# A two-layer attention and gate kernel: first stage in another order, gate spread over the first attention units, second attention's scores on 64 rows

## Chip, cores and metric

The kernel runs on all 8 cores of one Trainium2 chip, each core on its own part of the output and without exchange between them. The metric is the device time in microseconds of the slowest core. A core has a matrix engine (PE, whose weight loads are shown apart as PEld), a vector engine (DVE), a scalar engine (ACT), GpSimd (POOL) and SyncE (SP), which issues most DMAs. Each engine executes its own list of instructions in order; semaphores tie the lists together.

## What is computed

Two layers over x of shape (2, 1024, 512), each of them x + attention(layernorm(x)) * silu(ffn(layernorm(x))). Cut to what matters:

```python
# layer 0: 32 query heads and 8 key heads of 128, rope, keys nearer than 128 positions masked OUT
s = softmax(where(|i-j| < 128, -inf, q k^T / sqrt(128))) v @ Wo.T
# layer 0 gate
query = xn @ Wq.T;  top 8 of 128 slots by (query Wr^T)(keys Wr^T)^T + log_rel
aux   = softmax(query . sel_keys) @ sel_values @ Wvd.T @ Wvu.T
u     = clip(0.5 * log1p(var) / mean(log1p(var)) + 2.5 * sigmoid(gelu(xn @ Wu1.T + bu1) @ Wu2.T + bu2), 0, 5)
gate  = sigmoid(w1 * clip((u - .5) / 1.5, 0, 1) + bias), zero below 0.05
x     = x + s * silu(xn + gate * aux)
# layer 1: 32 query heads and 8 key heads of 16, rope, causal; ffn = x W^T + bias + low-rank update
x     = x + attn1(xn) * silu(ffn1(xn))
```

## The kernel before

A core takes one of the two batches for layer 0 as a whole (1024 tokens, 8 tiles of 128) and a quarter of its tokens for layer 1. Nearly every product is made in three passes (`hilo`: low x high, high x low, high x high, in fp32r), so each operand is split into a high and a low part by two engines: ACT writes the high part (`xT_hi`, `q_hi`, `k_hi`, `w_hi`), DVE or POOL the rest (`xT_lo`, `q_rest`, `k_lo`, `split_lo`).

**First stage.** x is loaded in two halves, normalized on DVE (`var0`, `xn0`), transposed on PE (`transposed`, fp32) and split. PE then makes six "lumps" (`lump(0)` to `lump(5)`: a head's key or query projection for half the tokens, 12 matmuls of 512 columns each), which go on through ACT (`raw_copy`), a half swap by DMA (`swap`), three POOL operations (`rope`), ACT (`q_hi`) and POOL (`q_rest`). Between the lumps stands layer 0's gate: the router's queries and scores, its top 8 (DVE), the hidden layer z with a gelu, the layer 1 weights `weff` (W plus the low-rank update), the softmax's transposes, the learned score, a chain of small DVE operations that makes the gate, and eight `aux` matmuls whose results DVE adds to xn (`g0_lin`). All of it stands ahead of the first `scores`.

**First attention.** 256 units (8 key heads, 8 query tiles, 4 heads), t = 0 to 255; in each step t PE makes `scores(t)`, an output projection, half a product with v, at some steps a lump or `v_fills`, and `transposes(t-2)`. Each engine's loop over t is written by hand in the same step numbers. `G0_AT` places the second halves of the gate's silu (`g0_out`) on DVE in steps 0 to 2. Unit t needs the query half of its own head: units 0 to 3 need lumps 2 to 5.

**Second attention.** Projections of all keys and values and of the own queries (`kv_proj`, `own_proj`), the two ffn tiles (`own_ffn`, 12 matmuls each), then eight groups (one key head with four query heads), each of five steps. K and q are stacked as [high, high, low, ...] in 64 rows per head (`k_stack`, `q_stack`) and transposed (`stack_T`), two heads over one another in 128 rows. `qTa` and `qTb` have, for each head of a pair, a copy in which the other head's 64 rows are zero, so that a full 128-row matmul gives one head's scores. Per group, `q_scores` makes 12 matmuls of 512 columns (query on PSUM partitions), from which DVE takes each query's maximum (`maximum`); POOL puts the maximum into the stack (`max_rows`); `k_scores` makes the transposed scores, ACT their exponential (`exp1`), DVE the diagonal mask, and `pv1` the product with v in four column strips of 32. `q_scores` runs `Q_AHEAD` = 20 matmuls ahead.

```python
            def k_scores(n):
                ...
                for i, at in STEPS[u]:
                    for h in range(2):
                        heads = qTb[:, g % 2, h, :].rearrange("r (p n) -> r p n", p=2)
                        last = pe.matmul(psum[:, KM + 2 * (n % NKM) + h, at:at + 2 * own_from(i)], kT1[:, g % 3, i * P:(i + 1) * P],
                                         heads[:, :, OB * i:], start=True, stop=True)
```

Of the kernel before, what the change touches and what calls it, by code (L numbers as in the profile page):

```python
# [58 lines left out]
def build(nc, a, out):  # L59

    ctx = ExitStack()
    with ctx:
# [22 lines left out]
        cs1 = sbuf(ctx, "cs1", [P, NT, 2 * D1])  # L85
        xts = ExitStack()
# [7 lines left out]
        k_st = sbuf(ctx, "k_st", [P, NT, KV1, 2, HS], R)  # L94
        acc = sbuf(ctx, "acc", [P, NT, E])
# [9 lines left out]
        with phx:  # L105
# [14 lines left out]
            with pre:  # L120
                pr_keysT = sbuf(pre, "pr_keysT", [P, P])
                pr_wr = sbuf(pre, "pr_wr", [P, P])
                pr_wrT = sbuf(pre, "pr_wrT", [P, P])
                pr_rkT = sbuf(pre, "pr_rkT", [P, P])
                pr_avT = sbuf(pre, "pr_avT", [P, EC, P])
                pr_wvdT = sbuf(pre, "pr_wvdT", [P, EC, P])
                pr_wvuT = sbuf(pre, "pr_wvuT", [P, E])
                pr_avd = sbuf(pre, "pr_avd", [P, P])
                pr_x = sbuf(pre, "pr_x", [P, (NBATCH - 1) * NT, E])
                pr_mask_k = sbuf(pre, "pr_mask_k", [P, 2, P])  # L130
                pr_mask_q = sbuf(pre, "pr_mask_q", [P, 512])
# [17 lines left out]
            with pha:  # L149
# [5 lines left out]
                zt = sbuf(pha, "zt", [P, S])  # L155
                sc = sbuf(pha, "sc", [P, NT, P])
# [475 lines left out]
        def _(pool):  # L632
# [157 lines left out]
            for q in (qTa, qTb):  # L790
                pool.memset(q[:].bitcast(F), 0.0)
# [1163 lines left out]
```

## Time and profile before

| | |
|---|---|
| median of 3 runs | 1465.1 us (1464.68 to 1466.98) |
| the profiled execution's own time | 1464.09 us |
| its span on the slowest core (core 0) | 1462.3 us (8 cores: 1457.7 to 1462.3) |
| PE busy | 1409.2 us, 96% |
| PEld / DVE / ACT / POOL busy | 1237.8 / 989.6 / 1049.5 / 562.4 us |
| mean granted TensorE clock, core 0 | 0.991 |

The device time is the span plus 1.8 us around it. PE is busy in nearly all of the span, so the time is PE's work plus the places in which it waits or gets half its clock; these lie at the two ends. "Granted clock" is the share of the full clock that the chip let TensorE have: 1.00 is 2.4 GHz, 0.50 is 1.2 GHz. A busy matmul can still be a slow one, since the ends of matmuls are modelled: durations are best read from start to start.

### The profile page before, as it was taken

How to read it: one execution, taken by the hardware profiler on the slowest of the kernel's cores; microseconds unless marked ns; L12 is line 12 of the kernel's file. 1: busy time of each engine (PE TensorE's matmuls, PEld its weight loads, DVE VectorE, ACT ScalarE, POOL GpSimd, SP SyncE). 2: the span in 40 equal slices, each digit the busy share in tenths (PEclk: the TensorE clock that was granted, in tenths of full speed). 3: DMA queues.
4: the chain of work that ended last, by engine and by line, in shares of the span. 5: the costliest groups of instructions: out<-in, count | busy, mean ns of one | idle time of the engine just before them, and what ended most of it. 6: DMA issues, size and time to landing. Idle time of an engine off the chain costs nothing.

```text
span 1462.3 us, 25114 instructions; the slowest of 8 cores (1457.7 to 1462.3 us)
## 1 busy us (share of the span) xinstructions
PE 1409.2 (96%) x9376; PEld 1237.8 (85%) x9376; DVE 989.6 (68%) x1984; ACT 1049.5 (72%) x1839; POOL 562.4 (38%) x473
## 2 busy tenths in 40 slices
PE   4989999999999999999999999999999999999987
PEld 3668999999998998999999999998999999887554
DVE  5875667666756666666666676666566777877775
ACT  2557777877767877887677778777677878764664
POOL 2745442544325423543244325432453342644000
PEclk9999999999999999999999999999999999999899
DMA  8232110111102101210011001101111014101000
GB/s 272 57 111 77 40 27 15 52 43 30 30 23 59 37 15 23 58 44 23 23 51 44 23 23 51 44 23 31 36 51 34 19 30 136 60 1 52 2 1 15
DMA packets 34907, 65.31 MB, mean 45 GB/s; under 512 B 5346, under 2 KB 5988, under 8 KB 34404
## 3 DMA queue, kind: packets, MB, share of 16 engines
q1 hardware_dynamic: 34208, 62.99, 15.4%
q8 instruction: 76, 1.25, 0.3%
q10 hardware_dynamic: 580, 0.72, 0.2%
q14 instruction: 43, 0.35, 0.1%
HBM read 38.52 MB, written 3.67 MB: 29 GB/s over the span
## 4 chain that ended last, share of the span: by engine, by line
PE 84%; issue 8%; DVE 5%; ACT 2%; DMA 1%; DVEq 1%; POOLq 0%; POOL 0%; ACTq 0%
PE psum L358 25%; PE psum L360 24%; PE psum L359 24%; PE psum L959 9%; DVE stat L1645 1%; DMA xn<-in_x 1%; ACT pT_hi L1332 1%; ACT probs L1317 0%; PE psum L1155 0%; DVE pT_lo L1660 0%; PE psum L924 0%; DVE xn L1624 0%; DVE xT_lo L1495 0%; DVE kT_lo L1505 0%; PE psum L810 0%
## 5 line engine op out<-in xcount | busy, mean ns | idle before, releaser
L1660 DVE TENSOR_TENSOR pT_lo<-psum,pT_hi 128x512 fp32r<-128x512 f32 (+1 forms) x512 | 295.6, 619 | 213.7 <-ACT pT_hi L1332 205.1
L1324 ACT ACTIVATE probs<-probs,stat 128x896 f32<-128x896 f32 x256 | 268.0, 1047 | 106.8 <-DVE stat L1652 106.3
L1317 ACT ACTIVATE probs<-psum,stat 128x896 f32<-128x896 f32 x256 | 259.1, 1012 | 46.6 <-DVE stat L1645 46.6
L1645 DVE TENSOR_REDUCE stat<-psum 128x1 f32<-128x896 f32 x256 | 279.4, 1091 | 8.8
L1332 ACT ACTIVATE pT_hi<-psum 128x512 fp32r<-128x512 f32 (+1 forms) x512 | 249.7, 543 | 14.4 <-PE psum L959 11.6
L358 PE MATMUL psum<-pT_hi,v_lo 128*128 128x256 f32 x896 | 249.9, 279 | 4.8 <-issue 4.8
L360 PE MATMUL psum<-pT_hi,v_hi 128*128 128x256 f32 x896 | 250.2, 279 | 0.0
L359 PE MATMUL psum<-pT_lo,v_hi 128*128 128x256 f32 x896 | 249.2, 278 | 0.0
L681 POOL TENSOR_TENSOR qT_lo<-q_f,qT_hi 128x512 fp32r<-128x512 f32 x64 | 82.8, 1294 | 411.6 <-ACT qT_hi L1243 411.6
L358 PE MATMUL psum<-kT_hi,qT_lo 128*128 128x512 f32 (+1 forms) x512 | 204.4, 399 | 0.2 <-ACT probs L1317 0.2
L360 PE MATMUL psum<-kT_hi,qT_hi 128*128 128x512 f32 (+1 forms) x512 | 187.7, 367 | 0.0
L359 PE MATMUL psum<-kT_lo,qT_hi 128*128 128x512 f32 (+1 forms) x512 | 187.1, 365 | 0.0
L959 PE MATMUL psum<-ident_r,probs_r 128*128 128x128 f32 x1792 | 182.0, 242 | 0.3 <-DVE pT_lo L1660 0.2
L959 PEld LDWEIGHTS psum<-ident_r,probs_r 128*128 128x128 f32 x1792 | 173.2, 140 | 10.8 <-issue 1.0
L358 PEld LDWEIGHTS psum<-pT_hi,v_lo 128*128 128x128 f32 x896 | 168.2, 188 | 8.5 <-issue 5.9
L359 PEld LDWEIGHTS psum<-pT_lo,v_hi 128*128 128x128 f32 x896 | 168.2, 188 | 2.5
L360 PEld LDWEIGHTS psum<-pT_hi,v_hi 128*128 128x128 f32 x896 | 169.4, 189 | 0.0
L672 POOL TENSOR_TENSOR swp<-swp,sinT 128x512 f32<-128x512 f32 x80 | 104.8, 1310 | 41.7 <-DMA swp<-raw 41.7
L670 POOL TENSOR_TENSOR q_f<-raw,cosT 128x512 f32<-128x512 f32 x64 | 84.3, 1318 | 86.7 <-ACT raw L1236 82.0
L1667 DVE TENSOR_TENSOR oT_lo<-psum,oT_hi 128x256 fp32r<-128x256 f32 x128 | 54.3, 424 | 90.8 <-ACT oT_hi L1341 89.9
L359 PEld LDWEIGHTS psum<-kT_lo,qT_hi 128*128 128x128 f32 x512 | 96.5, 188 | 11.8 <-issue 0.2
L358 PEld LDWEIGHTS psum<-kT_hi,qT_lo 128*128 128x128 f32 x512 | 95.7, 187 | 11.7 <-issue 0.6
(226 smaller groups left out, 2732.6 us busy)
## 6 DMA issues: line engine op xcount, KB each, us to landing
swp<-raw SPq DMA_DIRECT2D x160, 128.0 KB, 2.3
w_st<-in_wq SPq DMA_DIRECT2D x32, 256.0 KB, 2.6
w_st<-in_wo SPq DMA_DIRECT2D x32, 256.0 KB, 2.6
xn<-in_x SPq DMA_DIRECT2D x2, 1024.0 KB, 11.1
w_st<-in_wk SPq DMA_DIRECT2D x8, 256.0 KB, 2.6
pr_x<-in_x SPq DMA_DIRECT2D x1, 2048.0 KB, 21.4
w_st<-in_wv SPq DMA_DIRECT2D x8, 256.0 KB, 2.6
g_scratch<-xn SPq DMA_DIRECT2D x1, 2048.0 KB, 8.2
```

The lines of the kernel that those rows point to most:

```text
L358: pe.matmul(dst, ll, rh, start=start, stop=False)
L359: pe.matmul(dst, lh, rl, start=False, stop=False)
L360: return pe.matmul(dst, lh, rh, start=False, stop=stop)
L670: pool.tensor_tensor(dst, raw[:], cosT[:, cols], ALU.mult).then_inc(s["cos_mul"], 1)
L672: pool.tensor_tensor(swp[:], swp[:], sinT[:, cols], ALU.mult).then_inc(s["rope_mul"], 1)
L681: pool.tensor_tensor(qT_lo[:, j, cols], q_f[:], qT_hi[:, j, cols].bitcast(F), ALU.subtract)\
L959: last = pe.matmul(psum[:, TA + i // 4, (i % 4) * P:(i % 4 + 1) * P].bitcast(R), probs_r[:, t % 3, i * P:(i + 1) * P], ident_r[:], start=T ...
L1317: act.activation(probs[:, t % 3, :], psum[:, 2 * (t % 2):2 * (t % 2) + 2, :] .rearrange("p a n -> p (a n)")[:, 0:KEYS], ACT.Exp, bias=stat ...
L1324: act.activation(probs[:, t % 3, :], probs[:, t % 3, :], ACT.Copy, scale=stat[:, 2, t % 4:t % 4 + 1])\
L1332: act.activation(pT_hi[:, (t // 2) % 2, 4 * k:4 * k + n, (t % 2) * P:(t % 2 + 1) * P], psum[:, TA + k, 0:n * P].rearrange("p (k n) -> p k ...
L1645: dve.tensor_reduce(stat[:, 0, t % 4:t % 4 + 1], psum[:, 2 * (t % 2):2 * (t % 2) + 2, :] .rearrange("p a n -> p (a n)")[:, 0:KEYS], AX.X, ...
L1660: dve.tensor_tensor(pT_lo[dst], psum[:, TA + k, 0:n * P].rearrange("p (k n) -> p k n", k=n), pT_hi[dst].bitcast(F), ALU.subtract).then_inc ...
```

## The change

1. **Loads.** x comes in four quarters (`XG` = 2 tiles each) with a statistics group each; the keys and router weights come first on ACT's queue and have a semaphore of their own (`key_loaded`); the other batch's x (`pr_x`), the masks and the layer 1 weights come later on SP's queue.
2. **Router weights** are multiplied before the first transpose of x, and copied out of PSUM by ACT.
3. **Transposes** of xn and of the softmax take fp32r operands over the same memory (`xn_r`, `sc_r`) and four PSUM banks instead of two.
4. **Engines.** POOL makes `wa_lo` (DVE did); ACT copies the query, `pr_avd`, `auxvu` and scales `pr_b` (DVE did).
5. **The gate after the first scores.** Lumps 4 and 5, two `weff`, the learned score and the eight `aux` now stand in attention steps 0 and 1 (`ffn_after`); ACT copies each `aux` to memory (`aux_sb`), and DVE's additions, ACT's tanh and DVE's products follow in steps 2 to 7 (`G0_LIN_AT`, `G0_TANH_AT`, `G0_AT`); the result is stored in two halves. Head 0's later lumps move to steps 3, 5, 7, 9, its wo items to 8, 8, 9, 9.
6. **Second attention.** Scores read only the 64 rows of their head; the zero halves, their POOL memsets and one of two ACT copies go. The ffn matmuls are spread between `q_scores` 4 to 11 in PSUM banks 0 and 1, `ffn_lin` between the maxima.

```diff
-                    out += [(1, "q", 0, 0, 1), (3, "q", 0, 1, 1), (6, "q", 0, 2, 1), (9, "q", 0, 3, 1)]
+                    out += [(3, "q", 0, 0, 1), (5, "q", 0, 1, 1), (7, "q", 0, 2, 1), (9, "q", 0, 3, 1)]
...
-        G0_AT = {0: (1, 2, 3), 1: (4, 5), 2: (6, 7)}
+        G0_LIN_AT = {2: (0, 1, 2), 3: (3, 4, 5), 4: (6, 7)}
+        G0_TANH_AT = {3: (0, 1, 2), 4: (3, 4), 5: (5, 6), 6: (7,)}
+        G0_AT = {4: (0,), 5: (1, 2, 3), 6: (4, 5), 7: (6, 7)}
+        G0_STORE_AT = {5: 0, 7: 1}
...
+            def ffn_after(t):      # PE
+
+                if t == 0:
+                    lump(4)
+                    weff(2)
+                    weff(3)
...
+                    for t in range(4):
+                        aux(t)
+                elif t == 1:
+                    pe.wait_ge(s["gelu_out"], 1)
+                    pe.wait_ge(s["half_norm_ready"], 1)
...
+                    last.then_inc(s["learned_psum"], 1)
+                    lump(5)
+                    for t in range(4, NT):
+                        aux(t)
...
-                pe.matmul(psum[:, q_bank(m), :], qTa[:, g % 2, h, p * OWN + t * P:p * OWN + (t + 1) * P],
-                          kT1[:, g % 3, 512 * kc:512 * kc + 512], start=True, stop=True).then_inc(s["qm_psum"], 1)
+                rows = slice(HS * h, HS * h + HS)
+                pe.matmul(psum[:, q_bank(m), :], qTa[rows, g % 2, p * OWN + t * P:p * OWN + (t + 1) * P],
+                          kT1[rows, g % 3, 512 * kc:512 * kc + 512], start=True, stop=True).then_inc(s["qm_psum"], 1)
...
-                        heads = qTb[:, g % 2, h, :].rearrange("r (p n) -> r p n", p=2)
+                        rows = slice(HS * h, HS * h + HS)
+                        heads = qTb[rows, g % 2, :].rearrange("r (p n) -> r p n", p=2)
...
             for m in range(Q_AHEAD):
+                if 4 <= m < 4 + OT * EC:
+                    own_ffn((m - 4) // EC, (m - 4) % EC)
                 q_scores(m)
...
+            def ffn_after(t):      # ACT
+
+                if t == 0:
+                    raw_copy(4)
+                    q_hi(3)
+                    for n in range(4):
+                        aux_copy(n)
+                elif t == 1:
+                    gate_tanh(0)
+                    raw_copy(5)
+                    aux_copy(4)
+                    aux_copy(5)
+                    gate_tanh(1)
+                    q_hi(4)
+                    aux_copy(6)
+                    aux_copy(7)
...
-                    for h in range(2):
-                        rows = slice(HS * h, HS * h + HS)
-                        last = act.activation((qTa if what == "T1" else qTb)[rows, g % 2, h, :], psum[rows, t_bank(n), 0:512], ACT.Copy)
+                    last = act.activation((qTa if what == "T1" else qTb)[:, g % 2, :], psum[:, t_bank(n), 0:512], ACT.Copy)
```

How the order moves. ACT, from the transposed softmax to the second unit's exponential, **before** (`raw<-psum` is `raw_copy`, `qT_hi<-q_f` is `q_hi`, `sma<-sma` a tanh of the gate, `probs,stat<-psum` the exponential of a unit):

```order
L1299 ACTIVATE eT<-psum 128x1024 [waits eT_psum]
L1236 ACTIVATE raw<-psum 128x512 [waits swapped,cos_mul,prep_psum]
L1243 ACTIVATE qT_hi<-q_f 128x512 [waits roped]
L1306 ACTIVATE sma<-sma 128x8 [waits gate_in,weff_stored]
L1306 ACTIVATE sma<-sma 128x8 [waits gate_in]
L1309 ACTIVATE ex_a<-xn 128x512 [waits g0_lin] x3
L1243 ACTIVATE qT_hi<-q_f 128x512 [waits roped]
L1309 ACTIVATE ex_a<-xn 128x512 [waits g0_lin] x5
L1317 ACTIVATE probs,stat<-psum,stat 128x896 [waits negmax_ready]
```

and in the **change**:

```order
L1415 ACTIVATE probs<-probs,stat 128x896 [waits recip_ready]
L1408 ACTIVATE probs,stat<-psum,stat 128x896 [waits negmax_ready]
L1378 ACTIVATE sma<-sma 128x8 [waits gate_in]
L1280 ACTIVATE raw<-psum 128x512 [waits swapped,cos_mul,prep_psum]
L1373 ACTIVATE aux_sb<-psum 128x512 [waits aux_psum] x2
L1378 ACTIVATE sma<-sma 128x8 [waits gate_in]
L1287 ACTIVATE qT_hi<-q_f 128x512 [waits roped]
L1373 ACTIVATE aux_sb<-psum 128x512 [waits aux_psum] x2
```

The last lump's `raw_copy` and the high part of unit 2's query now stand behind the second unit's exponential and, the latter, behind the gate's second tanh; before, both stood ahead of every exponential.

PE, where the second attention's first scores begin, **before** (`w_hi,xT_lo` and the like are an ffn tile's matmuls, `kT,qTa` is `q_scores`):

```order
L1099 MATMUL psum<-ident_r,k_st 128x128 x16
L358 MATMUL psum<-w_hi,xT_lo 128x512
...
L360 MATMUL psum<-w_hi,xT_hi 128x512
L1099 MATMUL psum<-ident_r,q_st 128x128 x8
L1118 MATMUL psum<-kT,qTa 128x512 x16
L1099 MATMUL psum<-ident_r,q_st 128x128 x4
```

and in the **change**:

```order
L1141 MATMUL psum<-ident_r,k_st 128x128 x16
L1141 MATMUL psum<-ident_r,q_st 128x128 x8
L1159 MATMUL psum<-kT,qTa 128x512 x4
L371 MATMUL psum<-w_hi,xT_lo 128x512
L372 MATMUL psum<-w_lo,xT_hi 128x512
L373 MATMUL psum<-w_hi,xT_hi 128x512
L1159 MATMUL psum<-kT,qTa 128x512
```

Three ffn matmuls now stand ahead of each of eight `q_scores`, and none ahead of the stacks' transposes.

## Rows read from the trace of the kernel before

**Rows 1.** Busy time by stretch (columns: stretch, length, each engine's busy time, clock, DMA)
```profile
15.00:48.40 33.40, 28.70 (x111) 22.60 (x111) 25.37 (x54) 11.52 (x20) 13.85 (x10) 0.90 0.70 230
48.40:92.30 43.90, 37.01 (x130) 23.86 (x129) 32.86 (x65) 20.28 (x38) 28.07 (x20) 0.92 0.20 60
112.00:1300.00 1188.00, 1183.59 (x7881) 1075.18 (x7879) 795.49 (x1490) 916.74 (x1618) 485.05 (x381) 1.00 0.15 39
1358.00:1438.00 80.00, 72.34 (x695) 47.05 (x697) 64.30 (x199) 52.64 (x77) 4.08 (x19) 0.98 0.00 1
```

**Rows 2.** The same view for shorter stretches: where the granted clock fell, and one group
```profile
33.40:40.00 6.60, 6.17 (x15) 4.82 (x16) 6.33 (x20) 0.00 (x0) 0.00 (x0) 0.50 0.85 268
87.50:91.30 3.80, 3.80 (x5) 1.64 (x6) 3.45 (x6) 3.61 (x6) 1.27 (x1) 0.55 0.00 0
1352.00:1358.00 6.00, 5.12 (x17) 2.88 (x17) 5.12 (x16) 1.78 (x3) 0.65 (x3) 0.50 0.01 3
1372.00:1384.00 12.00, 11.06 (x112) 7.20 (x111) 10.03 (x32) 8.20 (x12) 0.64 (x3) 1.00 0.00 1
```

**Rows 3.** Timeline of PE, 33 to 108 us (start, duration, line, tiles, [wait before])
```profile
33.83 0.80 PE L358 MATMUL psum<-xT_hi,wa_lo 128*128 128x512 f32 x1 [1.41 <-DVE xT_lo L1495]
...
42.33 0.38 PE L874 MATMUL psum<-pr_keysT,pr_wrT 128*128 128x128 f32 x2
...
44.96 3.62 PE L887 MATMUL psum<-router,queryT 128*128 128x256 f32 x16
48.22 0.58 PE L358 MATMUL psum<-xT_hi,wq_lo 128*128 128x512 f32 x1
...
87.50 5.40 PE L924 MATMUL psum<-auxvu,eT 128*128 128x512 f32 x8 [3.78 <-DVE xn L1630]
...
97.99 0.40 PE L358 MATMUL psum<-kT_hi,qT_lo 128*128 128x512 f32 x1
...
100.14 0.47 PE L358 MATMUL psum<-kT_hi,qT_lo 128*128 128x512 f32 x1 [0.23 <-ACT probs L1317]
...
107.74 0.36 PE L358 MATMUL psum<-wkv_hi,xT_lo 128*128 128x256 f32 x1 [1.36 <-ACT raw L1236]
```

**Rows 4.** Timeline of POOL and DVE in the same stage
```profile
79.79 1.26 POOL L681 TENSOR_TENSOR qT_lo<-q_f,qT_hi 128x512 fp32r<-128x512 f32 x1 [3.66 <-ACT qT_hi L1243]
...
81.20 1.26 POOL L670 TENSOR_TENSOR q_f<-raw,cosT 128x512 f32<-128x512 f32 x1
...
83.79 1.26 DVE L1608 TENSOR_SCALAR sma<-sma 128x8 f32<-128x8 f32 x1
```

**Rows 5.** Timeline of PE, POOL and ACT ahead of the second attention
```profile
1338.82 1.55 PE L1099 MATMUL psum<-ident_r,k_st 128*128 128x128 f32 x16 [0.51 <-POOL k_st L767]
...
1344.94 8.76 PE L1118 MATMUL psum<-kT,qTa 128*128 128x512 f32 x16 [0.94 <-ACT qTa L1426]
```
```profile
1339.43 1.29 POOL L774 TENSOR_TENSOR q_st<-q,q_st 128x512 fp32r<-128x512 f32 x1 [0.67 <-ACT q_st L1385]
```
```profile
1343.70 2.41 ACT L1426 ACTIVATE qTa<-psum 64x512 fp32r<-64x512 f32 x4 [2.25 <-PE psum L1099]
```

**Rows 6.** Timeline of PE in one group of the second attention
```profile
1372.49 0.63 PE L1118 MATMUL psum<-kT,qTa 128*128 128x512 f32 x2
1372.96 0.46 PE L1099 MATMUL psum<-ident_r,q_st 128*128 128x128 f32 x4
1373.35 0.64 PE L1144 MATMUL psum<-p,v_st 128*32 128x256 f32 x8
1373.92 0.61 PE L1130 MATMUL psum<-qTb,kT 128*128 128x384 f32 x2
1374.37 0.62 PE L1118 MATMUL psum<-kT,qTa 128*128 128x512 f32 x2
```

**Rows 7.** DVE in two groups (1372 to 1396.8), and the maxima's last step in all eight
```profile
L1807 DVE CUSTOM_DVE_ANT_0 junk<-psum,mask_q 128x512 bf16<-128x512 f32 x16 | 10.4, 688 | 4.0 <-PE psum L1118 4.0
```
```profile
L1814 DVE TENSOR_TENSOR nm<-nm x8: 161/162/164, 1352.9 to 1437.5; 128x4 f32<-128x4 f32 x8
```

More of the change, by code:

```diff
@@ L603, in _ @@
             sp.wait_ge(s["w_ready"], NI)
-            sp.wait_ge(s["g0_stored"], 16)
+            for h in range(2):
+                sp.wait_ge(s[f"g0_stored{h}"], 16)
             sp.dma_start(g_s[:], g0b[:, 0:NT - 1, :]).then_inc(s["gx_loaded"], 16)
@@ L627, in _ @@
             sp.wait_ge(s["y_stored"], 16 * OT)
-            sp.wait_ge(s["g0_stored"], 16)
+            for h in range(2):
+                sp.wait_ge(s[f"g0_stored{h}"], 16)
         @block.gpsimd
@@ L890, in _, with z_half @@
             lump(2)
-            pe.wait_ge(s["aux_v_done"], 2)
-            for h in range(2):
+            pe.wait_ge(s["aux_loaded"], 16 * AUX_LOADS)
+            for c in range(EC):
+                last = pe.matmul(bank(3)[:, 0:P], pr_wvdT[:, c, :], pr_avT[:, c, :], start=(c == 0), stop=(c == EC - 1))
+            last.then_inc(s["aux_v_psum"], 1)
+            def z_half(h):
                 for c in range(EC):
@@ L896, in _ @@
                 last.then_inc(s["z_psum"], 1)
-                if h == 0:
-                    lump(3)
+            z_half(0)
+            pe.wait_ge(s["aux_v_done"], 1)
+            pe.matmul(bank(O), pr_avd[:], pr_wvuT[:], start=True, stop=True).then_inc(s["aux_v_psum"], 1)
+            z_half(1)
+            lump(3)
             weff(0)
-            lump(4)
-            for c in range(1, EC):
-                weff(c)
+            weff(1)
             pe.wait_ge(s["att_exp"], 1)
             for t in range(NT):
-                last = pe.matmul(psum[:, t // 4, (t % 4) * P:(t % 4 + 1) * P], sc[:, t, :], ident[:],
+                last = pe.matmul(psum[:, TA + t // 4, (t % 4) * P:(t % 4 + 1) * P].bitcast(R), sc_r[:, t, :], ident_r[:],
@@ L917, in _ @@
[L917 to L929 removed]
+            def aux(t):
+                if t < 2:
+                    pe.wait_ge(s["eT_done"], 1)
+                else:
+                    pe.wait_ge(s["aux_copied"], t - 1)
+                pe.matmul(bank(TA + t % 2), eT[:, t, :], auxvu[:], start=True, stop=True).then_inc(s["aux_psum"], 1)
@@ L1794, in _, with junk @@
             own_out(1)
-            for t in range(OT):
-                ffn_lin(t)
+            def junk(k):
+                return (ra, rb)[k // 2][:].bitcast(BF)[:, 512 * (k % 2):512 * (k % 2) + 512]
             def maximum(m):
```

477 lines of the change are left out of this document (250 added, 227 removed).

## The prediction

> **What bounds the kernel now.** I read the busy time by stretch first. From 112 to 1300 us PE is busy 1183.6 of 1188.0 us at full clock [rows 1]: that is 81% of the span, and the change takes no matmul from it. What can be won lies at the ends. From 15.0 us, where PE's first matmul starts, to 92.3 the granted clock is 0.90 and 0.92, and PE is idle for 11.6 us by the two rows [rows 1]; in the second attention PE is busy 72.3 of 80 us with DVE at 64.3 [rows 1]. Then I looked at where the clock fell: three stretches at 0.50 to 0.55, each after PE had waited or had issued thinly [rows 2]; the one at 87.5 us followed an idle time of 3.78 us [rows 3]. Last I read the timelines of both ends for who is waited for.
>
> The sum is made against the profiled execution, 1464.1 us; the median of the runs is 1.0 above it, which I add at the end. A difference under 0.2% (2.9 us) is one that a measurement of this kernel can't tell from none.
>
> **First stage, up to the router's end.** The change loads x in quarters, but DVE normalizes and splits the same tiles, and its list to the fourth `xT_lo` is as long as before: I keep the start of lump 0. After query 0 come four transposes; four banks and fp32r shorten the way to the second query, which starts at 33.83 [rows 3], by an estimated 0.8. The low clock behind it (33.4 to 40.0, [rows 2]) I keep, since PE still waits just before it. The four kinds of preparatory matmuls from 42.33 to 44.96 [rows 3] are gone from here: the keys' part goes into the idle start, the values' part comes back later. So the router ends at 48.22 - 0.8 - 2.6 = 44.8 instead of 48.22.
>
> **First stage, router to unit 2.** Before, unit 2's scores would start at 95.2 (97.99, [rows 3], less the 2.8 us of the lump that moves behind it; 12 matmuls at 0.233). The stretch is 47.0 us for 36.6 us of PE work: lumps 2 to 5, 11.2; both z, 5.6; four `weff`, 7.0; eight `aux`, 7.0; the softmax's transposes 0.9, the learned score 1.7, the sum 0.3, two units' scores 2.9. The work after is 38.0, since the values' part adds 1.9 and the fp32r transposes save 0.5. Two waits remain. `weff(0)` now waits for ACT's scaling of `pr_b`, which stands behind the raw copy of lump 3: about 1.9. The softmax's exponentials (ACT, 2.5 and a table load of 1.3) end 0.7 after `weff(1)`. Together 40.6 from the router's end. Unit 2 in addition waits for its query: `q_hi(4)` stands on ACT behind the gate's second tanh, and the DVE chain ahead of that tanh took 4.6 us with steps of up to 1.26 [rows 4]. `q_rest(4)` ends about 41.5 after the router's end, 0.9 late.
>
> **First stage, unit 3.** Here the change makes a new wait. Lump 5 leaves PE 37.1 after the router's end. From its raw copy at 37.7 follow three POOL operations, `q_hi` and `q_rest`, at 1.3 each and 0.6 for `q_hi` [rows 4, 5]; POOL can start them only after `q_rest(4)` at 41.5, as it works in order. So unit 3's query is there at 47.3, while PE has only unit 2's scores and transposes to do and is free at 43.6: a stall of 3.7. Unit 3 starts at 44.8 + 47.3 = 92.1 instead of 97.3 (100.14 less that lump, [rows 3]): **-5.2**. Behind it the wait of 1.36 before `v_fills` [rows 3] goes, as DVE and ACT catch up in the stall: **-1.4**. But PE has been idle for 3.7 us, and after 3.78 idle us it got 0.55 of its clock for 3.8 us [rows 2, 3]: **+1.7**. The gate's work in steps 2 to 7 (8 additions and 8 products on DVE, 8 tanh on ACT, each 0.6 to 0.7) is 1.9 us a step on engines that have 68% and 72% of the time taken; it is hidden by `v_fills` (some 11 us of PE in step 4: 96 matmuls of 256 columns at half of 0.233) and the lumps in 5, 7 and 9. Without that cover it would cost up to 2 us. The store in halves lies on no path unless POOL's wait for the second half delays the wo splits, whose projection comes in step 10; cost taken as nothing, at most 2. Bounds of the stage: 0 (another 5 us of stall) and -14.6 (no stall and no low clock at 33.4).
>
> **Ahead of the second attention.** PE had the key stacks at 1338.82, then the second ffn tile, and the first `q_scores` at 1344.94 [rows 5]. Now both tiles move: the query stack is ready at 1340.72 (1339.43 + 1.29, [rows 5]), its transposes take 0.8 and ACT's copy one operation of 0.6 instead of two (2.41 for four, [rows 5]), so the scores start at 1342.4. The first tile's 2.5 us, which covered the wait for POOL's `k_st`, leave a wait and no gain. The 20 scores ahead are bound by DVE at 0.61 a maximum; with three ffn matmuls in between, eight of them are bound by PE at 0.93, and `ffn_lin` adds two DVE operations of 0.69. Both lists end 2.5 earlier than before: **-2.5** (bounds 0 and -4).
>
> **The groups.** Eight groups take 12.1 us each (1352.9 to 1437.5 in seven intervals, [rows 7]). A pair of `q_scores` takes 0.47 and a pair of `k_scores` 0.45 [rows 6]. Two matmuls on different 64 rows don't occur in this trace. The nearest row is `pv1` in four column strips: 8 instructions of 256 columns in 0.57 us (1373.35 to 1373.92, [rows 6]), where the router's 16 such instructions take 3.26 [rows 3], 0.204 each and 1.63 for eight: strips overlap nearly threefold. So I take the pairs as overlapping: 6 x 0.21 for `q_scores`, and 0.9 for `k_scores`, whose narrow blocks gain less: 2.2 us. Against it stands the step between array shapes. Four transposes ahead of `pv1` take 0.39 instead of 4 x 0.056 [rows 6], an excess of 0.17; six more such steps arise in a group, where scores and transposes had one shape: +0.9 of PE's time. DVE has 10.03 us of work in a group of 12.0 [rows 2] and waited 4.0 in two groups for scores [rows 7], so at most 2.0 can be won and 1.0 would remain idle by my count of the five steps; ACT loses 1.2 of 8.2 us [rows 2]. I take 1.1 a group, between 0 and 2: 7 x 1.1 = **-7.7**. In the tail two groups of `k_scores` and one copy on ACT: **-1.2**.
>
> The Trainium skill (TensorEngine Tiling, Tiling Modes) says that a change of tiling mode drains the engine; the excess of 0.17 us in [rows 6] agrees with it. Were every such step on PE's path without cover by DVE, its rule would leave 1.3 us a group of PE's 2.2, near what I take. The same page (Performance Considerations) says that tiling doesn't speed up what empties PSUM; by that alone DVE's 10.03 us would be the floor.
>
> **Sum.** -5.2 - 1.4 + 1.7 - 2.5 - 7.7 - 1.2 = -16.3: 1447.8 for the profiled execution, 1448.8 as a median. POOL's two memsets (3.5 us at 1329) go for nothing: the key stacks behind them wait for the query stack that ACT hands over later.
>
> **Rivals.**
> - *Query chain in time.* POOL's and ACT's lists run ahead of unit 3, no stall, no low clock after it: the stage gives 9.9 + 1.4 = 11.3. For it: lump 5 is early enough to lack only 2.9 us. Against: `q_hi(4)` behind the gate. 1465.1 - 11.3 - 11.4 = 1442.4. Chance 0.17.
> - *The pairs do not overlap* (the change doesn't do what it says in the second attention): PE keeps its 2.2 us and gets the shape steps, of which DVE's slack leaves +0.5 a group. For it: the second matmul of a pair waits for a maximum of its own. Against: the strips of `pv1`. 1465.1 - 4.9 - 2.5 + 3.5 - 0.6 = 1460.6. Chance 0.13.
> - *The clock falls in the groups* (slower). With pairs side by side PE streams 6.1 us of 11; when it issued one 512-column matmul per 0.61 us, the clock went to 0.50 [rows 2], while at 12.0 us a group it stayed 1.00 [rows 2]. At half clock a group costs 6.1 more on PE: 15.7 against 12.1. Seven groups: +25, so 1465.1 - 4.9 - 2.5 + 25 = 1483. It decides from the point where 4 of 7 groups run at half clock. Against: 11 us with 55% streaming are nearer to the groups before than to the thin stretch. Chance 0.05.
> - *Both ends give nothing*: more stall at unit 3 and no overlap, within 0.2%: chance 0.03.
>
> **Numbers.** My forecast has the remaining 0.62, by itself 1443 to 1455. The range 1438 to 1461 takes in the first two rivals with their bounds and leaves out the others, some 0.1. Faster by over 0.2%: 0.62 + 0.17 + 0.13 = 0.92; within it 0.03; slower 0.05.
>
> **What would show it.** Unit 3's first scores near 92 with a PE wait of 3 to 5 us on POOL's `qT_lo` ahead of them, the clock low just behind; `v_fills` without a wait. `q_scores` starting 2.5 us nearer to the key stacks than before. In the groups: pairs of scores that start within 0.05 us of each other, 11.0 us between the maxima's last steps, DVE busy over 0.9 of each, clock 1.00. It is wrong if the pairs start 0.21 apart, if the groups stay at 12, if unit 3 has no wait, or if the clock in the groups is under 0.9.

## The result and the profile after

| | before | after |
|---|---|---|
| median | 1465.49 us (10 runs) | 1503.05 us (10 runs) |
| ratio | | 1.0244, 95% interval 1.0221 to 1.0267 |
| the profiled execution's own time, and its span on the slowest core (core 0) | 1464.09 and 1462.3 us | 1503.55 and 1501.7 us |
| PE / DVE / ACT busy | 1409.2 / 989.6 / 1049.5 us | 1432.9 / 981.6 / 1046.9 us |

The change makes the kernel slower by 2.4%. Some executions of any of these kernels are several per cent longer, with a lower clock on the cores of one half of the chip; ratios here and below leave them out and medians do not, so the two need not agree to the last digit.

PE is busy 23.7 us longer although it has no more matmuls, and longer by less than the span. So part of the loss is a slower clock and part is waiting. By stretch, core 0 (the columns of [rows 1]):

```profile
15.00:60.00 45.00, 29.78 (x128) 23.57 (x129) 26.01 (x69) 16.23 (x32) 21.50 (x17) 0.94 0.57 172
60.00:112.00 52.00, 44.71 (x181) 30.74 (x181) 30.62 (x55) 29.32 (x54) 26.85 (x19) 0.89 0.22 65
112.00:150.00 38.00, 33.38 (x224) 30.16 (x223) 24.95 (x43) 23.75 (x43) 9.77 (x8) 0.96 0.24 77
150.00:200.00 50.00, 44.23 (x269) 39.10 (x268) 25.09 (x48) 33.94 (x62) 27.10 (x22) 0.93 0.20 53
200.00:1340.00 1140.00, 1135.48 (x7533) 1032.56 (x7532) 767.24 (x1445) 871.35 (x1538) 455.27 (x359) 1.00 0.14 37
1362.00:1396.00 34.00, 32.23 (x99) 16.62 (x100) 17.16 (x44) 8.38 (x14) 1.23 (x4) 0.50 0.09 31
1398.00:1402.00 4.00, 3.28 (x36) 2.04 (x34) 3.49 (x13) 3.03 (x4) 0.00 (x0) 1.00 0.01 2
1406.00:1426.00 20.00, 19.21 (x138) 10.04 (x130) 12.58 (x42) 8.55 (x12) 0.88 (x5) 0.50 0.01 2
```

Two places are new. From 112 to 200 us, where the kernel before had PE busy nearly throughout at 1.00 [rows 1], PE is idle for 10.4 us and the clock is under 1.00. And behind 1362 us the clock is 0.50 for 34 us, and afterwards changes between 1.00 and 0.50.

The timeline of PE has the waits (start, duration, line, tiles, the wait before):

```profile
55.76 1.22 PE L928 MATMUL psum<-pr_wvuT,pr_avd 128*128 128x512 f32 x1 [4.48 <-ACT pr_avd L1336]
...
67.09 1.12 PE L860 MATMUL psum<-pr_b,pr_a 128*128 128x512 f32 x2 [1.91 <-ACT pr_b L1359]
...
101.14 0.77 PE L371 MATMUL psum<-kT_hi,qT_lo 128*128 128x512 f32 x1 [4.51 <-issue]
...
159.34 0.77 PE L371 MATMUL psum<-wo_hi,oT_lo 128*128 128x512 f32 x1 [5.77 <-POOL wo_lo L687]
...
1360.67 1.04 PE L1141 MATMUL psum<-ident_r,k_st 128*128 128x128 f32 x10 [3.28 <-POOL k_st L801]
```

The wait on `wo_lo` is the one that the prediction priced at nothing; the wait on `pr_avd` is in no part of it. The latter comes from further back: ACT stood still for 9.9 us ahead of the logarithm of the row norms, and what PE needed was queued behind it:

```profile
53.13 0.22 ACT L1326 ACTIVATE half_norm<-pr_sm 128x16 f32<-128x16 f32 x1 [9.86 <-DVE pr_sm L1622]
...
55.40 0.30 ACT L1336 ACTIVATE pr_avd<-psum 128x128 f32<-128x128 f32 x1
```
```profile
42.76 2.47 DVE L1572 BATCH_NORM_STATS2 pr_st<-pr_x 128x6 f32<-128x512 f32 x4 [7.33 <-DMA pr_x<-in_x]
```

`pr_x`, the 2 MB of the other batch's rows, was issued at 4.6 us before the change and landed at 26; now it stands behind the first lump's swap on SP, is issued at 31.4 and lands at 42.7. DVE's statistics of it (from 33.7 us on before, from 42.8 now), the logarithm, the scores' copies and `pr_avd` follow one another. No run put this load back to its place, so this chain is read from the trace and not shown by an experiment. It is also the part in which core 0 differs most from the others: PE's wait on `pr_avd` is 4.5 us here, 0.5 to 2.4 on six cores and nothing on core 3.

**The difference as a sum** (spans of core 0, +39.4 us; times are starts in the two traces). First fill of v: 111.8 before, 114.4 after, +2.6. Second fill: 416.5 before, 435.3 after, so +16.2 in units 4 to 67. From there to the key stacks +3.1: 64 units take 308.1 us instead of 307.0, at full clock and without a wait. Key stacks to the maxima's last step of the first group: 24.0 us instead of 14.1, +9.9. Seven groups: 93.3 us instead of 84.6, +8.7. The tail -1.1. Together 39.4. The first term is core 0's own: over the eight cores the first fill came at 107.3 to 111.8 before and at 105.7 to 114.4 after, 0.9 later on average. The loss between the first and the second fill is steadier, 16.2 us on core 0 and 15.7 on core 3. In the first group four cores take 24.0 us and four 18.5.

The maxima's last step in the eight groups, to be read against [rows 7], and one place at full clock where pairs of 64-row scores can be seen:

```profile
L1898 DVE TENSOR_TENSOR nm<-nm x8: 161/162/164, 1384.7 to 1478.0; 128x4 f32<-128x4 f32 x8
```
```profile
1398.48 0.48 PE L1159 MATMUL psum<-kT,qTa 64*128 64x512 f32 x2
1398.89 0.53 PE L1141 MATMUL psum<-ident_r,k_st 128*128 128x128 f32 x4
1399.35 0.59 PE L1188 MATMUL psum<-p,v_st 128*32 128x160 f32 x16
1399.88 0.51 PE L1174 MATMUL psum<-qTb,kT 64*128 64x512 f32 x2
1400.22 0.64 PE L1159 MATMUL psum<-kT,qTa 64*128 64x512 f32 x2
```

A pair of `k_scores` of 512 columns gives way to the next work after 0.34 us (1399.88 to 1400.22), where a zero-padded pair of only 384 columns took 0.45 [rows 6]. A pair of `q_scores` takes 0.41, the change of array shape behind it included, instead of 0.47. So at full clock the pairs do overlap.

Ahead of the groups the clock is not the whole loss. One `q_scores` and its three ffn matmuls take 2.32 us at half clock (from the start of one `q_scores` to that of the next, core 0):

```profile
1366.83 0.79 PE L1159 MATMUL psum<-kT,qTa 64*128 64x512 f32 x1
...
1369.15 0.79 PE L1159 MATMUL psum<-kT,qTa 64*128 64x512 f32 x1
```

The same four matmuls with `q_scores` on 128 rows, also at half clock (ffn_spread_only below, core 0), take 1.71:

```profile
1342.09 0.63 PE L1117 MATMUL psum<-kT,qTa 128*128 128x512 f32 x1
...
1343.80 0.63 PE L1117 MATMUL psum<-kT,qTa 128*128 128x512 f32 x1
```

The 0.6 us between them go with the two changes between 64 and 128 rows.

### The profile page after: what moved, and what is told of

The parts are those of the page before. It is cut to its first block, busy times and chain, and to the rows that moved or that the text cites. A ratio compares the mean times of both kernels' runs of the same rounds, so it can differ in the third digit from the quotient of the medians.

```text
span 1501.7 us, 25114 instructions; the slowest of 8 cores (1484.9 to 1501.7 us)
## 1 busy us (share of the span) xinstructions
PE 1432.9 (95%) x9376; PEld 1243.4 (83%) x9376; DVE 981.6 (65%) x1976; ACT 1046.9 (70%) x1840; POOL 561.9 (37%) x474
## 3 DMA queue, kind: packets, MB, share of 16 engines
q1 hardware_dynamic: 34256, 62.99, 14.9%
## 4 chain that ended last, share of the span: by engine, by line
PE 81%; issue 9%; DVE 4%; ACT 2%; DMA 2%; POOL 1%; DVEq 1%; POOLq 0%; SPq 0%; ACTq 0%
PE psum L371 24%; PE psum L372 23%; PE psum L373 23%; PE psum L997 9%; DMA xn<-in_x 1%; DMA pr_x<-in_x 1%; PE psum L860 1%; ACT pT_hi L1425 1%; ACT probs L1408 1%; PE psum L945 0%; PE psum L1199 0%; DVE pT_lo L1738 0%; DVE pr_st L1572 0%; DVE stat L1723 0%; POOL wo_lo L687 0%
## 5 line engine op out<-in xcount | busy, mean ns | idle before, releaser
L371 PE MATMUL psum<-wo_hi,oT_lo 128*128 128x512 f32 x256 | 100.8, 394 | 6.3 <-POOL wo_lo L687 5.8
```

The source lines that it names most:

```text
L371: pe.matmul(dst, ll, rh, start=start, stop=False)
```

## The experiments

"Time" is the ratio to the kernel before on the same chip, with its 95% interval. The first four take the change apart.

**first_stage_only**, **second_part_only**, **rows64_only**, **ffn_spread_only.** The core of the edits:

```diff
 rows64_only (on the kernel before)
-pe.matmul(psum[:, q_bank(m), :], qTa[:, g % 2, h, ...], kT1[:, g % 3, ...])
+pe.matmul(psum[:, q_bank(m), :], qTa[rows, g % 2, ...], kT1[rows, g % 3, ...])
 ffn_spread_only (on the kernel before)
-own_ffn(0)   # ahead of the key stacks
-own_ffn(1)   # behind them
 for m in range(Q_AHEAD):
+    if 4 <= m < 4 + OT * EC:
+        own_ffn((m - 4) // EC, (m - 4) % EC)
     q_scores(m)
```

> The changed kernel with the second attention of before (zero-padded 128-row scores, both ffn tiles ahead of the scores). Theory (the two halves of the change lose time on their own): own_proj ends some 22 us later than before (1357 instead of 1335) and the rest runs as before at full clock, so 1465.5 + 22 = 1487. Rival (the first stage only shifts, and the second attention alone makes the loss, as the slope of the 64 units is a matter of the run and not of the kernel): under 1475. Clock behind 1360: 1.00 by both.

Measured: 1484.1 us, 1.0111 (1.0065 to 1.0158), 3 us less than the theory's 1487. The clock is 1.00 in the groups on all cores, and 0.74 to 0.84 between 1360 and 1380, like the low stretch [rows 2] has ahead of them.

> The kernel before with the whole second attention of the change (64-row scores, ffn matmuls between the q_scores). Theory: the granted clock falls to 0.50 behind the key stacks and comes and goes in the groups, 8.7 us longer over seven groups and 10.4 ahead of them, less 1.2 in the tail: 1465.5 + 18 = 1483. Rival (the clock fell because of something that the first stage left behind, e.g. the shifted time): clock 1.00, pairs overlap, 1454.

Measured: 1.0152 (1.0094 to 1.0209), 1492.1 us. The clock falls without the first stage too: 0.81 between 1380 and 1440 us on core 0. The rival fell. From the key stacks to the first group's last maximum it took 19.3 us on core 0 and 24.0 on core 3. The time is above the theory's 1483.

> The kernel before with 64-row scores alone; both ffn tiles stay ahead of the scores. Theory A (the 64-row pairs leave TensorE too little to do, so the clock falls in the groups): clock under 0.9 in the groups, 5 to 20 us slower, 1470 to 1485. Theory B (the clock falls because of the idle time of 3.3 us at the key stacks and the thin stretch of q_scores behind it, and only recovers late): key stacks without that wait, clock 1.00 in the groups, 11 us each, 1465.5 - 8.9 = 1457.

Measured: 1.0071 (1.0031 to 1.0110). It is theory A's outcome: the key stacks waited 0.5 us only, and yet the clock fell in the groups (core 0):

```profile
1380.00:1440.00 60.00, 54.74 (x530) 30.83 (x530) 44.49 (x142) 34.27 (x50) 3.22 (x15) 0.83 0.01 1
```

Core 6 had 0.94 in the same 60 us. Its maxima's last steps (DVE's row for that core):

```profile
L1811 DVE TENSOR_TENSOR nm<-nm x8: 161/163/164, 1350.5 to 1432.1; 128x4 f32<-128x4 f32 x8
```

Seven groups took 81.6 us there; in the kernel before core 6 took 84.8 (1351.0 to 1435.8). That is a gain of 0.46 a group at nearly full clock, not 1.1. Core 4, at 0.97, took 11.6 a group as well.

> The kernel before with its zero-padded 128-row scores, but the ffn matmuls spread between the first q_scores. Theory A: the clock stays near 1.00 in the groups, as their streaming is that of before (12.1 us each); the stretch ahead of them may fall to 0.50 for some us: 1463 to 1470. Theory B: wait of 3.3 us at the key stacks, clock 0.50 behind it, groups at 12.1 to 15.7: 1475 to 1485.

Measured: 1.0022 (0.9980 to 1.0064). Theory A: clock 1.00 in the groups, 12.1 to 12.3 us each. The spread by itself gives nothing: PE waits 3.3 us at the key stacks, and from there to the first group's last maximum it takes 15.0 to 16.1 us instead of 14.1.

**Which of the scores, and is it their pairing?** Three kernels on the one before: 64-row scores in an order that keeps neighbours on the same 64 rows, 64-row `q_scores` alone, 64-row `k_scores` alone.

```diff
 rows64_unpaired
-Q_CHUNKS = [(p, h, t, kc) for p in range(2) for t, kc in (...) for h in (1, 0)]
+Q_CHUNKS = [(p, h, t, kc) for p in range(2) for h in (1, 0) for t, kc in (...)]
-for i, at in STEPS[u]:
-    for h in range(2):
+for h in range(2):
+    for i, at in STEPS[u]:
```

> The kernel before with 64-row scores, but in an order in which neighbours use the same 64 rows (three q_scores of one head half, then three of the other; in k_scores all blocks of one half first), so that most of them can't run side by side. Theory S (the clock falls since pairs that run side by side leave TensorE streaming too small a part of the time): the matmuls start 0.21 us apart again, clock 1.00 in the groups, groups 12.1 to 12.5 us, 1466 to 1470. Theory N (the clock falls because only 64 of the rows work in each of them, paired or not): clock 0.6 to 0.9 in the groups as with the paired ones, 1475 to 1485.

> The kernel before with 64-row q_scores alone, k_scores zero-padded. 12 of a group's matmuls (1.2 us of PE) are halved. Theory S: less streaming than before but more than with both; if there is a level at which the clock stays, this may hold it: 1460 to 1466 with clock 1.00, or clock 0.85 to 0.95 and 1466 to 1472. Theory N: half of the 64-row matmuls, clock near 0.9, 1470.

> The kernel before with 64-row k_scores alone, q_scores zero-padded. k_scores lose some 0.9 us of PE per group. The long 512-column q_scores stay on all rows. By theory S clock nearer to 1.00 than with the 64-row q_scores; 1460 to 1468. The stretch ahead of the groups (only q_scores) then reads as in the kernel before: clock 0.75 to 0.8 between 1340 and 1360.

Measured: 1.0179 (1.0107 to 1.0251), 1.0162 (1.0089 to 1.0236), and 0.9966 (0.9939 to 0.9993). Theory S fell: without pairs PE streams as long as before, and the clock is lowest of all.

```profile
1380.00:1440.00 60.00, 58.90 (x399) 32.94 (x398) 34.86 (x109) 26.05 (x38) 2.56 (x12) 0.51 0.00 1
```

`q_scores` alone on 64 rows are the worst of the paired forms, with 16.3 us a group on core 0 (its row):

```profile
1380.00:1440.00 60.00, 55.75 (x380) 32.72 (x383) 34.99 (x109) 28.21 (x40) 1.92 (x9) 0.61 0.00 1
```

The 64-row `k_scores` alone leave the clock at 1.00 on every core and are slightly faster than the kernel before, by 0.3%: 11.6 to 11.8 us a group.

**Is it 64 rows without a partner, wherever they are?** A second edit sits in the same kernel at a place that doesn't touch this: unused bytes ahead of `xT`.

> k_rows64_only with the k_scores' blocks in an order in which neighbours use the same 64 rows (no pairs side by side; q_scores stay zero-padded), and with 448 bytes of unused SBUF ahead of xT, which puts everything behind it at the addresses that it has in the changed kernel. Theory P (the clock falls when matmuls of 64 rows stream alone, with no partner in the other rows): clock under 0.8 in the groups, 14 us and more each, 1475 or more. Theory Q (only the 512-column q_scores on 64 rows do it): clock 1.00, groups 11.7 to 12.0, 1463 to 1468. On the addresses: if they cause the slope of the 64 units between two fills, 308.1 us instead of 307.0 from one v_hi to the next, +2.2 us by the fourth; if not, 307.0.

Measured: 0.9997 (0.9987 to 1.0007), with the 4 us or so that the bytes cost (below). Theory P fell, Q stood; core 0:

```profile
1380.00:1440.00 60.00, 54.75 (x546) 31.79 (x548) 49.98 (x157) 36.42 (x54) 3.20 (x15) 1.00 0.01 1
```

**Is it the array work or the form?**

```diff
 q_rows64_filler (on q_rows64_only)
+if h == 1:
+    pe.matmul(psum[:, q_bank(m), :], kT1[:, g % 3, 0:P], kT1[:, g % 3, ...], ...)   # 128 rows, overwritten
 q_half_columns (on the kernel before)
-pe.matmul(psum[:, q_bank(m), :], qTa[...], kT1[:, g % 3, 512 * kc:512 * kc + 512], ...)
+pe.matmul(psum[:, q_bank(m), 0:256], qTa[...], kT1[:, g % 3, 512 * kc:512 * kc + 256], ...)
```

> q_rows64_only with one more 512-column matmul on all 128 rows for each pair of q_scores (into the same PSUM bank, overwritten by the score), which gives back the array work, rows times columns, that the 64-row form takes away. Theory W (what counts is the array work done in a group): clock 1.00 in the groups, 12.2 us each and more by the filler's 6 x 0.21 where DVE doesn't cover it, 1466 to 1472. Theory F (the form of 64 rows in the q_scores is what the clock reacts to): clock 0.5 to 0.75 as in q_rows64_only, 1490 or more.

> The kernel before, all scores on 128 rows, but each q_score computes only 256 of its 512 columns (left out: the other keys' part of the row maxima; the maxima read the 256 columns twice, so DVE's work is as before, and 40 is added so that no exponential overflows). The array work of q_scores is halved as in q_rows64_only, in the form of before. Theory W: the clock falls in the groups, to 0.5 to 0.75, 1480 or more. Theory F: clock 1.00, groups at the level where DVE bounds them, 11.2 us: 1460.

Measured: 1.0046 (1.0016 to 1.0075) and 0.9986 (0.9956 to 1.0016). One result against each theory. The filler brings the clock back on all cores, at 13.4 us a group, so the 64-row form doesn't pull it down whatever stands beside it (F fell). Half the columns in the old form (this kernel leaves out half of the keys in the maxima) take away just as much of the array work, and the clock stays at 1.00 on five cores in all of the 60 us, though PE was busy least of all there. W as it was put, with 0.5 to 0.75 and 1480 or more, fell. Core 0 of the two kernels:

```profile
1380.00:1440.00 60.00, 53.83 (x503) 33.33 (x503) 44.43 (x138) 34.64 (x50) 2.65 (x13) 1.00 0.01 1
1380.00:1440.00 60.00, 50.34 (x558) 35.92 (x558) 48.32 (x153) 40.45 (x60) 3.04 (x15) 1.00 0.01 1
```

Yet something of W is left. On cores 2, 3 and 6 of q_half_columns the clock fell for some us late in the groups (0.94, 0.94 and 0.97 over the 60 us), which it did on no core of the kernel before. Core 2, first q_half_columns, then before:

```profile
1425.00:1440.00 15.00, 13.13 (x123) 9.18 (x123) 10.38 (x33) 7.43 (x11) 0.81 (x4) 0.77 0.01 2
```
```profile
1425.00:1440.00 15.00, 12.58 (x146) 7.83 (x145) 9.99 (x35) 9.73 (x14) 0.64 (x3) 1.00 0.00 1
```

| kernel | clock, 1380 to 1440 us, core 0 (all cores) | PE busy of 60 us, core 0 | us a group (of seven), core 0 (all cores) |
|---|---|---|---|
| before | 1.00 (1.00) | 53.4 | 12.1 (12.0 to 12.1) |
| rows64_only | 0.83 (0.70 to 0.97) | 54.7 | 12.0 (11.6 to 13.3) |
| rows64_unpaired | 0.51 (0.50 to 0.59) | 58.9 | 14.5 (14.5 to 15.9) |
| q_rows64_only | 0.61 (0.61 to 0.86) | 55.8 | 16.3 (13.4 to 16.5) |
| k_rows64_only | 1.00 (1.00) | 54.6 | 11.6 (11.6 to 11.8) |
| k_rows64_unpaired | 1.00 (1.00) | 54.8 | 12.0 (11.6 to 12.0) |
| q_rows64_filler | 1.00 (1.00) | 53.8 | 13.4 (13.3 to 13.4) |
| q_half_columns | 1.00 (0.94 to 1.00) | 50.3 | 11.7 (11.7 to 12.0) |

PE's busy time is no measure of its work here, as a matmul at half clock is busy longer.

What is shown: the clock falls in the groups when the `q_scores` run on 64 rows and no matmul on all rows stands beside each pair. Four single explanations do not order the eight kernels. The pairing does not (paired and unpaired both fall, and `k_scores` fall in neither form), nor does the idle time of PE, nor the number of changes between 64 and 128 rows, of which q_rows64_filler has no fewer than q_rows64_only. Rows times columns alone does not either: q_rows64_only and q_half_columns have the same, and rows64_only, with less than q_rows64_only, keeps the higher clock on seven of eight cores. But less array work may bring the kernel nearer to the edge, as the three cores of q_half_columns suggest. What in the chip reacts to it stays open.

**The ffn tiles.** Two kernels on k_rows64_only: the first tile left ahead of the key stacks and the second spread, and both spread.

> k_rows64_only with the first ffn tile left ahead of the key stacks (it covers the wait for POOL's k_st) and only the second spread between q_scores 4 to 7. Theory B' (the stretch of bare q_scores ahead of the groups loses 3 to 4 us to half clock, and the spread matmuls keep TensorE busy there while the first tile keeps the cover): clock of 1340 to 1360 up from 0.83, first combine 1.5 to 3 us earlier: 1460 to 1461.5, faster than k_rows64_only's 1463.2. Rival (the maxima bound the stretch and ffn_lin only moves into it): same as k_rows64_only, 1463.

> k_rows64_only with both ffn tiles spread as in the change. Theory: the wait of 3.3 us at the key stacks is open and half clock follows, as in ffn_spread_only, but the groups stay at 1.00 and 11.7 us: 1462 to 1466. If the clock falls in the groups here too, the spread shares in the change's loss: 1475 or more.

Measured: 0.9974 (0.9962 to 0.9985) and 0.9996 (0.9986 to 1.0007). With the cover kept, the first group's last maximum comes 12.6 us behind the key stacks on three cores and 14.0 to 14.1 on the others (14.1 before), but the clock there was no higher, and the medians of this kernel and of k_rows64_only are the same (1463.2): theory B' is not confirmed. With both tiles spread it is 14.9 to 16.2, and the gain of the `k_scores` is gone.

**First stage.** Four kernels on first_stage_only; all but the first have 64 unused bytes ahead of `xT` too (see the addresses below), and the two without the gate's work leave out its 8 additions, 8 tanh and 6 of its 8 products. The tables that give the gate's work its steps, the store of its halves and the first wo items:

```diff
 gate_dense_wo_early
-G0_LIN_AT = {2: (0, 1, 2), 3: (3, 4, 5), 4: (6, 7)}
-G0_STORE_AT = {5: 0, 7: 1}
+G0_LIN_AT = {2: (0, 1, 2, 3), 3: (4, 5, 6, 7)}
+G0_STORE_AT = {5: 0, 6: 1}
-wo items of group 0 at 8, 8, 9, 9
+wo items of group 0 at 6, 6, 7, 8
 first_stage_no_gate_work: G0_LIN_AT = {}, G0_TANH_AT = {}, G0_AT = {5: (3,), 7: (7,)}
 wo_items_earlier: wo items at 7, 7, 8, 8
 first_stage_store_early: first_stage_no_gate_work with G0_AT = {3: (3,), 4: (7,)},
   G0_STORE_AT = {4: 0, 5: 1}, wo items at 6, 6, 7, 8
```

> The changed first stage alone, with the gate's work packed into steps 2 to 5 (instead of 2 to 7), its halves stored in steps 5 and 6, and the first wo items back at steps 6, 6, 7, 8. Theory (POOL's late wo splits cost 5.8 us and 2.5 of half clock behind them): the PE wait on wo_lo goes, first_stage_only's 1484.1 less 8: 1476; DVE and ACT are fuller in steps 3 to 5, so 1 to 4 of it may come back as waits for pT. Rival (the gate work itself is what delays, whatever the place): as much wait in steps 3 to 6, 1484 or more.

Measured: 1.0115 (1.0050 to 1.0180), 1485.8 us. The wait on `wo_lo` was gone, but PE waited 4.8 us for `v_lo` (0.8 in first_stage_only) and 5.9 ahead of unit 3's scores (4.5). Both theories had a half of it.

> The changed first stage alone without the gate's 8 additions, 8 tanh and 6 of its 8 products (left out: the gated values are not computed, xn is stored nearly as it is), everything else at its place, and with 64 bytes of unused SBUF ahead of xT, so that xT lies 512 bytes from where it was before. Theory: the waits that the gate work causes go (0.8 at v_lo, 3.0 ahead of pv, part of the 4.5 ahead of unit 3, part of the 5.8 on wo_lo), 1484 less 6 to 9: 1475 to 1478. Rival (the wo items' later steps and q_rest's order on POOL make the 5.8, gate or no gate): 5.8 stays and the sum is 1480. On the addresses: a multiple of 512 makes the slope vanish (307.0 us) if it comes from the place within 512 bytes; else 308.1.

Measured: 1476.5 us, 1.0074 (1.0056 to 1.0092). The total is in the theory's range for another reason: some 4 of the 7.5 us came from the 64 bytes (1.1 for each 64 of the 256 units), and the waits shrank only by 0.8 at `v_lo`, 0.5 ahead of unit 3 and some 2 ahead of the product with v. The wait on `wo_lo` stayed (6.4 us on core 0), as the rival had it.

> first_stage_only with the first wo items at steps 7, 7, 8, 8 instead of 8, 8, 9, 9 (gate work as in the change), and with 64 bytes of unused SBUF ahead of xT (first_stage_no_gate_work showed 307.0 us with it). Theory: POOL's wo splits come before the ropes of the step-7 lump, the wait of 5.8 us on wo_lo shrinks to under 1 and the half clock behind it goes: 1484.1 - 3.6 (addresses) - 7 = 1473 to 1475. Rival (the second half of the store or DVE takes its place): 1479 to 1481.

Measured: 1481.9 us, 1.0092 (1.0060 to 1.0123): the rival, near enough. That is 2.2 us less than first_stage_only, and the bytes alone are worth some 4, so the earlier items gave nothing. POOL now waited for the store itself. In its list of waits (tile `wo_lo`, us and times):

```profile
  DMA g_scratch<-xn: 6.2, 1
  ACT wo_hi L1274: 1.3, 1
```

> first_stage_no_gate_work (the same work of the gate left out, the same 64 bytes ahead of xT) with the two halves of xn stored in steps 4 and 5 instead of 5 and 7, and the wo items at steps 6, 6, 7, 8 as before the change. Theory (POOL's split of the first wo item waits for the second half's store to land; its staging buffer is freed late, the next items are loaded late): the wait of 5.8 to 6.4 us and the half clock behind it go, 1476.5 - 8 = 1468 to 1470. Rival (something else at steps 7 to 9, such as DVE or ACT, is late anyway): under 3 us gained.

Measured: 1467.3 us, 1.0016 (0.9993 to 1.0038), 9.2 us less than first_stage_no_gate_work. The edit moves the store and the wo items together; the items moved alone gave nothing (wo_items_earlier), so the store's step decides. With both early the stage behind 112 us is again nearly as before the change (core 0):

```profile
112.00:150.00 38.00, 36.07 (x241) 32.24 (x241) 20.02 (x38) 24.82 (x44) 16.43 (x13) 1.00 0.27 81
150.00:200.00 50.00, 50.00 (x331) 45.19 (x331) 31.97 (x62) 39.47 (x73) 24.78 (x20) 1.00 0.17 43
```

**Addresses.** Two tiles of 448 bytes together were moved ahead of `xT`, so all behind them lies 448 bytes further on. The starts of a fill's first `v_hi` and of the next fill's, core 0, in the kernel before and with these 448 bytes put into it (k_rows64_unpaired):

```profile
416.52 0.60 ACT L1347 ACTIVATE v_hi<-psum 128x512 fp32r<-128x512 f32 x1 [0.35 <-PE psum L360]
...
723.52 0.60 ACT L1347 ACTIVATE v_hi<-psum 128x512 fp32r<-128x512 f32 x1 [0.35 <-PE psum L360]
```
```profile
414.11 0.60 ACT L1349 ACTIVATE v_hi<-psum 128x512 fp32r<-128x512 f32 x1 [0.37 <-PE psum L361]
...
722.14 0.60 ACT L1349 ACTIVATE v_hi<-psum 128x512 fp32r<-128x512 f32 x1 [0.37 <-PE psum L361]
```

307.00 and 308.03 us. In the changed first stage 64 more bytes, 512 in all, bring 306.98 back (first_stage_no_gate_work: 426.36 and 733.34). So the shift of the tiles is the cause of the slope, and not the changed first stage. That it is the place within 512 bytes rests on the one multiple that was tried.

> k_rows64_half_spread with 480 bytes of unused SBUF ahead of xT, so that xT_hi starts on a multiple of 512 bytes (before: 32 bytes behind one; in the changed kernel: 480 behind one). If only the place 480 behind a multiple costs: 307.0 us from fill to fill and 1463.2 as without. If a multiple of 512 helps: under 306.5 and 1459 to 1461.5.

Measured: 0.9984 (0.9966 to 1.0002). With 480 bytes, which by the layout in the kernel put `xT_hi` on a multiple of 512, it is no faster than before: 307.4 us from fill to fill (419.70 to 727.08), between the other two.

**The change with both causes taken out.** `q_scores` on 128 rows, 64 bytes ahead of `xT`, all else as changed.

> The whole change with two edits: q_scores zero-padded on 128 rows as before (k_scores stay on 64), and 64 bytes of unused SBUF ahead of xT. Theory: clock 1.00 in the groups, 11.7 us each; the slope of 307.0 us; left is the first stage's loss of 14 to 15 us and the thin stretch behind the key stacks: 1476 to 1482. If the clock still falls in the groups, the spread ffn tiles or the first stage share in it: 1490 or more.

Measured: 1480.3 us, 1.0091 (1.0073 to 1.0109). The clock is 1.00 in the groups from 1400 us on, on all cores. The two causes together were worth 22.7 of the change's 37.6 us. The rest is the first stage and the thin stretch (15.6 us from the key stacks to the first group's last maximum, with the half clock reaching into the first two groups on core 0).

## Why the prediction was wrong

It had 1448.8, in a range of 1438 to 1461; it came out at 1503.1.

- **To the router's end: right.** 44.8 predicted; the matmul behind the router starts at 44.4.
- **Router to unit 2: failed on core 0, less on the others.** The step counted PE's work and two waits. It did not follow the DMAs that the change moves on SP's queue. `pr_x` was issued 27 us later and landed 17 us later, ACT's list stood behind the logarithm that needs it, and PE waited 4.5 us for `pr_avd` (0 to 2.4 on the other cores). Half clock behind that wait (0.50 from 55 to 60 us) took 2.5 more, by an estimate. The wait of 1.9 us on `pr_b` came as predicted.
- **Unit 3's stall: mechanism right, time wrong.** A wait of 4.5 us on every core (3.7 predicted), on core 0 with POOL's `qT_lo` just ahead of it and half clock behind it. But unit 3 started at 101.1 on core 0, not at 92.1, to a good part because of the step above; on the others it started at 93.0 to 100.0. The gain of 6.6 by the first fill did not come: the fill is 2.6 us later on core 0 and 0.9 on average, though a lump of 2.8 us had moved behind it.
- **The gate's work hidden, the store and the wo splits "at most 2": failed.** The prediction said that the store lies on no path unless POOL's wait for its second half delays the wo splits, and priced that at nothing. That is what happened, at 9.2 us by first_stage_store_early (5.8 to 6.4 of wait; the rest is half clock behind it, 0.50 from 160 to 163 us in the change, and smaller waits). The bound left out the loop: the split frees the staging buffer, the next wo items are loaded only then, and their splits stand on POOL behind a rope's three operations. The gate's own work cost some 3 us more, by an estimate (7.5 of first_stage_no_gate_work less the bytes' 4).
- **Ahead of the second attention, -2.5: failed.** The spread alone gave +0.9 to +2.0 from the key stacks to the first group, as PE's wait of 3.3 us opened with the cover gone and half clock followed. With the 64-row scores it was +9.9 on core 0: at half clock one of the `q_scores` and its three ffn matmuls take 2.32 us, not 0.93. Of that, 1.71 is the half clock, and 0.6 the two changes between 64 and 128 rows, which the prediction charged in the groups (0.17 each) and left out here.
- **The groups, -7.7: failed twice.** The pairs overlapped about as priced: 0.41 us for a pair of `q_scores`, where the prediction's terms make 0.21 and 0.17 for the change of shape. But what PE saved did not come off the group. At nearly full clock the 64-row scores gained 0.46 us a group, not 1.1. The 64-row `k_scores` alone gave that, paired (11.6 to 11.8 us) or not (11.6 on seven cores; 12.0 on core 0, whose clock was still 0.81 between 1360 and 1380), and q_half_columns shows that halving the columns of `q_scores` gave no more (11.7 us). That the groups are then bound by DVE's maxima and the chains between the engines is my reading; it was not tried. And the clock fell, on core 0 of the change to 0.67 between 1380 and 1440 us: a group took 13.3 us there and 12.2 to 12.7 on the others. The rival for this had a chance of 0.05 and a time of 1483; second_part_only came out at 1.0152, or 1488 on the 1465.5 of before. Its mechanism, that PE streams less, does not explain the fall: q_half_columns streams as few columns per group and has 0.94 to 1.00.
- **The rival's evidence was weighed wrongly.** "11 us with 55% streaming are nearer to the groups before than to the thin stretch" set a level between two points for which no row existed.
- **The tail, -1.2:** -1.1, right in size; no run took it apart. The slope over the 256 units, some 4 us, was in no part.

The Trainium skill (TensorEngine Tiling, Performance Considerations) was cited for tiling that doesn't speed up what empties PSUM. The groups at full clock agree in direction: they gained 0.3 to 0.5 us where PE's own sum made 1.3. But they stayed at 11.6 to 11.8 us, above DVE's 10.0 us of work in a group [rows 2], so no run shows DVE to be the whole limit.

## What to carry to other kernels

Where a change moves DMAs on a queue, follow the largest one to its landing and to the engine that works in order behind its user; where a buffer is shared through a store, follow the whole loop of store, split, free buffer and next load, and don't bound it by its first link. When matmuls are put on half of the rows, try each group of them by itself, count the changes of array shape wherever they fall, and look at the granted clock on all cores before believing a gain: here one group kept the clock and the other lost it. Read a wait on all cores too, since the slowest one may have had bad luck with a load. The part worth keeping here is the 64-row `k_scores`, 0.3% faster by itself (0.9966, 0.9939 to 0.9993), and about the same with the second ffn tile spread (0.9974, 0.9962 to 0.9985).

## What the runs showed of the hardware

- 64-row `q_scores` bring the granted clock down to 0.51 (rows64_unpaired), 0.61 (q_rows64_only) or 0.83 (rows64_only) on core 0, in a stretch where the same scores on 128 rows, and 64-row `k_scores`, keep 1.00. Cores of one run differ: in rows64_only 0.56 to 1.00 between 1420 and 1440 us.
- PE's busy time says little about it: the clock was 1.00 with PE busy 50.3 of 60 us (q_half_columns, core 0), and 0.51 with 58.9 (rows64_unpaired).
- Two changes between 64 and 128 rows around a 512-column matmul went with 0.6 us at half clock (2.32 against 1.71).
- Moving the large tiles by 448 bytes makes 64 units of matmuls 1.03 us longer (307.00 to 308.03), by 512 bytes not at all (306.98), by 480 bytes 0.4 (307.38).
